# Second layer's norm and first attention projection as one block, and the first convolution's weight product ahead of its aggregation

### What is the reference?

```python
# layer 0: two graph convolutions, dinv = rsqrt(degree)
x = x @ W
norm = dinv[src_l] * ew_l * dinv[dst_l]
out = segment_sum(norm[:, None] * x[src_l], dst_l)
return out + b                     # relu between the two
...
# the attention of layer 0, dots = k^T v per head, over all nodes
out = einsum('bhnd,bhde->bhne', q, dots) / n
return einsum('bnf,cf->bnc', out, Wout) + bout
...
# layer 1: graph attention, first its projection
h = (x @ W).reshape(n, H, C)
es = einsum('nhc,hc->nh', h, a_src)[src]
ed = einsum('nhc,hc->nh', h, a_dst)[dst]
...
# the two layers
xn = _layernorm(x, axis=-1)
x = x + _L0_gnn_ref(xn, ...) + _L0_mix_ref(xn[None], ...)[0]
x = x + _L0_ffn_ref(_layernorm(x, axis=-1)[None], ...)[0]
xn = _layernorm(x, axis=-1)
x = x + _L1_gnn_ref(xn, ...) + _L1_mix_ref(xn[None], ...)[0]
x = x + _L1_ffn_ref(_layernorm(x, axis=-1)[None], ...)[0]
```

### What was edited?

The prologue loads `L0_gnn_W1`. For 49 of its 52 batches TensorE also transposes one block of normed rows, and multiplies it by the weights; ScalarE norms the rows one by one, copies both results out of PSUM, and the product stands in `acc` in place of the rows; `table[0]` holds it, scaled. Behind `conv0` one block, `stage_border`, takes the place of the fold and the dense stage: VectorE scales by `dinv` and adds the bias, ScalarE applies relu and scales, TensorE folds the small matrices beside that. `stage_norm_project` takes the place of `stage_layernorm` and `stage_gat_project`: its loads of rows and of weights are issued at its start on two queues, statistics are taken by groups of 7 blocks, and norm, transposes (straight from `xn`), product and copies go on block by block. The 256 columns are copied from PSUM by ScalarE where VectorE did it before. `stage_layernorm`, `stage_mix0_fold`, `led`, `project_rows`, `stage_gcn_dense` and `stage_gat_project` are gone. `iota`, hot tiles, the aggregations and all later stages are the same.

```diff
+def stage_prologue(nc, k, edges, tile_last, tile_src, steps_dst, x, w, acc, xn, table, to_clear):
...
+                sp.dma_start(w_sb[:, :, :], w.rearrange("(c p) n -> p c n", p=P)).then_inc(w_there, 16)
...
-                dve.wait_ge(normed, NB)
+                dve.wait_ge(projected, NB)
                 for b in range(DVE_GROUPS * CG):
-                    nc.vector.tensor_scalar(acc[:, b, 0:D], xn[:, b, :], k.dinv[:, b:b + 1], None, ALU.mult).then_inc(scaled, 1)
+                    nc.vector.tensor_scalar(acc[:, b, 0:D], acc[:, b, 0:D], k.dinv[:, b:b + 1], None, ALU.mult).then_inc(scaled, 1)
...
+                def turn_rows(b):
+                    pe.wait_ge(normed, b + 1)
+                    if b >= 2:
+                        pe.wait_ge(projected, b - 1)
+                    for c in range(2):
+                        last = nc.tensor.transpose(psC[:, b % 2, c * P:(c + 1) * P], xn[:, b, c * P:(c + 1) * P], k.ident[:, :])
+                    last.then_inc(xt_turned, 1)
+                def project(b):
+                    pe.wait_ge(xt_copied, b + 1)
+                    for c in range(2):
+                        last = nc.tensor.matmul(psC[:, b % 2, D:2 * D], xt[:, b % 2, c * P:(c + 1) * P], w_sb[:, c, :], start=(c == 0), stop=(c == 1))
+                    last.then_inc(made, 1)
...
                 for n in range(BATCHES):
                     g = n // per
+                    if n < NB:
+                        turn_rows(n)
...
                     last.then_inc(histed, 1)
+                    if n < NB:
+                        project(n)
...
+                def normalise(b):
+                    nc.scalar.activation(xn[:, b, :], acc[:, b, 0:D], ACT.Identity, scale=rstd[:, b:b + 1], bias=lower[:, b:b + 1]).then_inc(normed, 1)
+                AHEAD = 6
+                per = P // BATCH
                 act.wait_ge(normable, 1)
-                for g in range(SG):
-                    for b in range(g * CG, (g + 1) * CG):
-                        nc.scalar.activation(xn[:, b, :], acc[:, b, 0:D], ACT.Identity, scale=rstd[:, b:b + 1], bias=lower[:, b:b + 1]).then_inc(normed, 1)
-                    move(g)
-                    if g:
-                        move_turned(g - 1)
-                move_turned(SG - 1)
+                for b in range(AHEAD):
+                    normalise(b)
+                for n in range(BATCHES):
+                    if n < NB:
+                        act.wait_ge(xt_turned, n + 1)
+                        nc.scalar.activation(xt[:, n % 2, :], psC[:, n % 2, 0:D], ACT.Copy).then_inc(xt_copied, 1)
+                    if n + AHEAD < NB:
+                        normalise(n + AHEAD)
+                    if n % per == 0 and n:
+                        move(n // per - 1)
+                    if n % per == 7 and n > per and n // per - 1 < TAIL_GROUP:
+                        move_turned(n // per - 1)
+                    if n < NB:
+                        act.wait_ge(made, n + 1)
+                        act.wait_ge(normed, n + 1)
+                        nc.scalar.activation(acc[:, n, 0:D], psC[:, n % 2, D:2 * D], ACT.Copy).then_inc(projected, 1)
+                move(SG - 1)
+                for g in range(TAIL_GROUP, SG):
+                    move_turned(g)
...
-                act.wait_ge(normed, NB)
+                act.wait_ge(projected, NB)
                 for b in range(DVE_GROUPS * CG, NB):
-                    nc.scalar.activation(acc[:, b, 0:D], xn[:, b, :], ACT.Copy, scale=k.dinv[:, b:b + 1]).then_inc(scaled_act, 1)
+                    nc.scalar.activation(acc[:, b, 0:D], acc[:, b, 0:D], ACT.Copy, scale=k.dinv[:, b:b + 1]).then_inc(scaled_act, 1)
...
+def stage_border(nc, k, acc, bias, table, wq, wout_t):
...
+        with nc.Block() as block:
+            @block.sync
+            def _(sp):
+                sp.dma_start(b_sb[:, :], on_all(bias)).then_inc(b_there, 16)
+                sp.dma_start(wo_sb[:, :, :], wout_t.rearrange("(g p) c -> p g c", p=P)).then_inc(w_there, 16)
+                sp.dma_start(wq_sb[:, :, :], wq.rearrange("(g p) c -> p g c", p=P)).then_inc(w_there, 16)
+                for g in range(NG):
+                    sp.wait_ge(scaled, (g + 1) * CG)
+                    sp.dma_start(in_blocks(table)[:, g * CG:(g + 1) * CG, :], acc[:, g * CG:(g + 1) * CG, 0:D]).then_inc(stored, 16)
+                sp.wait_ge(stored, 16 * NG)
+            @block.vector
+            def _(dve):
+                dve.wait_ge(b_there, 16)
+                for b in range(NB):
+                    nc.vector.scalar_tensor_tensor(out=acc[:, b, 0:D], in0=acc[:, b, 0:D], scalar=k.dinv[:, b:b + 1], in1=b_sb[:, :],
+                                                   op0=ALU.mult, op1=ALU.add).then_inc(biased, 1)
+            @block.scalar
+            def _(act):
+                for b in range(NB):
+                    act.wait_ge(biased, b + 1)
+                    nc.scalar.activation(acc[:, b, 0:D], acc[:, b, 0:D], ACT.Relu, scale=k.dinv[:, b:b + 1]).then_inc(scaled, 1)
+                    if b == 3 * CG:
+                        act.wait_ge(made, 4)
+                        nc.scalar.activation(a1[:, :, :], pa[:, :, :], ACT.Copy).then_inc(copied, 1)
+                    if b == 5 * CG:
+                        act.wait_ge(folded, 1)
+                        nc.scalar.activation(k.mix[:, :, :], pm[:, :, :], ACT.Copy).then_inc(kept, 1)
+            @block.tensor
+            def _(pe):
+                pe.wait_ge(w_there, 32)
+                for g in range(4):
+                    nc.tensor.matmul(pa[:, g, :], k.dots[:, g, :], wo_sb[:, g, :], start=True, stop=True).then_inc(made, 1)
+                pe.wait_ge(copied, 1)
+                for c in range(2):
+                    for g in range(4):
+                        last = nc.tensor.matmul(pm[:, c, :], wq_sb[:, g, c * P:(c + 1) * P], a1[:, g, :], start=(g == 0), stop=(g == 3))
+                last.then_inc(folded, 1)
...
+def stage_norm_project(nc, k, x_from, acc, w, w_t, a_cols, heads, esd, table, pair_table, node_dram, mixer, xn_dram):
+    H = heads
+    W = D // H + 2
+    W2 = D + 2 * H
+    ALL = W2 + INNER1
+    PO = 4
+    AHEAD_STATS, AHEAD_ROWS = CG + 5, 5
+    with ExitStack() as ctx:
...
+            @block.sync
+            def _(sp):
+                for g in range(NG):
+                    sp.dma_start(acc[:, g * CG:(g + 1) * CG, 0:D], in_blocks(x_from)[:, g * CG:(g + 1) * CG, :]).then_inc(x_there[g], 16)
+                for g in range(NG):
+                    b = slice(g * CG, (g + 1) * CG)
+                    sp.wait_ge(normed, (g + 1) * CG)
+                    sp.dma_start(in_blocks(xn_dram)[:, b, :], xn[:, b, :]).then_inc(mixer.xn_stored, 16)
+                    if g:
+                        sp.wait_ge(kept, g * CG)
+                        sp.dma_start(in_blocks(table)[:, b.start - CG:b.start, :], acc[:, b.start - CG:b.start, 0:H * W]).then_inc(stored, 16)
+                sp.wait_ge(finished, NB)
+                sp.dma_start(in_blocks(pair_table), esd[:, :, :]).then_inc(stored, 16)
+                sp.wait_ge(kept, NB)
+                sp.dma_start(in_blocks(table)[:, NB - CG:NB, :], acc[:, NB - CG:NB, 0:H * W]).then_inc(stored, 16)
+                sp.wait_ge(stored, 16 * (NG + 1))
+                sp.wait_ge(mixer.xn_stored, 16 * NG)
...
+                def statistics(b):
+                    dve.wait_ge(x_there[b // CG], 16)
+                    then(nc.vector.bn_stats(stats[:, b % CG, :], acc[:, b, 0:D]))
+                def roots(g):
+                    n = g % 2
+                    settle()
+                    if g >= 2:
+                        dve.wait_ge(normed, (g - 1) * CG)
+                    group_moments(nc, dve, v, c, stats, mean[:, n, :], raw[:, n, :], t[:, n, :])
+                    then(nc.vector.tensor_scalar(square[:, n, 0:CG], raw[:, n, :], 1e-5, None, ALU.add))
+                    settle()
+                    then(nc.vector.reciprocal(t[:, n, :], square[:, n, 0:CG]))
+                    settle()
+                    then(nc.vector.tensor_tensor(t[:, n, :], t[:, n, :], raw[:, n, :], ALU.mult))
+                    settle()
+                    nc.vector.tensor_scalar(square[:, n, CG:2 * CG], t[:, n, :], float(D), 1e-24, ALU.mult, ALU.max).then_inc(squared, 1)
+                def inverse(g):
+                    n = g % 2
+                    dve.wait_ge(rooted, g + 1)
+                    then(nc.vector.reciprocal(root[:, n, :], dev[:, n, :]))
+                    settle()
+                    sharpen_inverse_root(nc, dve, v, c.n, square[:, n, :], root[:, n, :], spare[:, n, :])
+                    c.n += 4
+                    settle()
+                    then(nc.vector.tensor_copy(mixer.rn[:, g * CG:(g + 1) * CG], root[:, n, CG:2 * CG]))
+                    nc.vector.scalar_tensor_tensor(out=lower[:, n, :], in0=mean[:, n, :], scalar=-1.0, in1=root[:, n, 0:CG],
```

(182 more changed lines are left out.)

209 lines of the change are left out of this document (11 added, 198 removed).

### What does the profiler show before the change?

How to read it: one execution, slowest core, us unless ns; L and a number is a source line. 1 busy time by engine, 2 the same in 40 slices (tenths; PEclk the granted TensorE clock), 3 DMA queues, 4 the chain that set the end, 5 groups by cost and what they waited for, 6 DMA issues and landing times. The chain is left out here.

```text
span 6549.0 us, 83147 instructions
## 1 busy us (share of the span) xinstructions
PE 4479.6 (68%) x16388; PEld 3012.2 (46%) x16389; DVE 3943.3 (60%) x13248; ACT 2282.8 (35%) x7991; POOL 3610.3 (55%) x3642
## 2 busy tenths in 40 slices
PE   2477777655555676996557777775366666678798
PEld 2355555444444464664324444443244444434566
DVE  9655566455555564334467777777478788765110
ACT  1233333100000022221157777775345455533222
POOL 0477777357777722221567777753777777600232
PEclk5688888777777787998767777776667776788899
DMA  3333333233333332323554444432544444432221
GB/s 133 108 110 110 111 111 111 74 104 104 104 103 103 103 101 90 80 68 87 160 157 117 115 115 117 115 97 65 116 127 129 129 128 128 113 121 76 64 34 27
DMA packets 409516, 681.61 MB, mean 104 GB/s; under 512 B 88120, under 2 KB 292388, under 8 KB 407665
## 3 DMA queue, kind: packets, MB, share of 16 engines
q0 software_dynamic: 181552, 458.16, 26.8%
q1 hardware_dynamic: 213536, 213.17, 10.4%
q10 hardware_dynamic: 14112, 6.90, 0.5%
HBM read 557.34 MB, written 108.96 MB: 102 GB/s over the span
## 5 line engine op out<-in xcount | busy, mean ns | idle before, releaser
L2043 POOL DMA_INDIRECT gat_rows<-table,src_idx x1664 | 1648.0, 990 | 598.2 <-issue 446.4
L157 POOL DMA_INDIRECT conv_rows<-table,tile_src x1568 | 1500.6, 957 | 813.3 <-issue 469.4
L2106 PE MATMUL gat_bank<-gat_rows,gat_hot 128*128 128x264 f32 (+1 forms) x3328 | 1319.0, 536 | 554.1 <-DVE acc L1975 378.2
L191 PE MATMUL conv_part<-conv_rows,conv_hot 128*128 x3328 | 1090.5, 496 | 695.6 <-POOLq L150 630.7
L191 PEld LDWEIGHTS conv_part<-conv_rows,conv_hot 128*128 128x128 f32 x3328 | 820.7, 255 | 974.0 <-issue 817.7
L228 DVE TENSOR_TENSOR acc<-acc,conv_part 128x256 f32 x1664 | 701.4, 421 | 843.9 <-PE conv_part L191 719.7
L2106 PEld LDWEIGHTS gat_bank<-gat_rows,gat_hot 128*128 128x128 f32 x3328 | 759.7, 256 | 896.4 <-DVE acc L1975 575.2
L2150 ACT ACTIVATE gat_rows<-gat_rows 128x64 f32<-128x64 f32 (+1 forms) x4160 | 1164.4, 366 | 0.1
L1975 DVE TENSOR_TENSOR acc<-acc,gat_bank 128x264 f32 (+1 forms) x1664 | 703.1, 423 | 370.9 <-PE gat_bank L2106 216.6
L215 DVE TENSOR_SCALAR conv_hot<-iota,lane,weight 128x128 f32<-128x128 f32 x1664 | 448.0, 358 | 5.7 <-PEq L91 5.7
L1413 ACT ACTIVATE mid_xt<-mid_pt 128x512 f32<-128x512 f32 x49 | 29.1, 596 | 1089.6 <-PE mid_pt L1250 1089.4
(11 more groups left out here) (560 smaller groups left out, 5950.1 us busy)
## 6 DMA issues: line engine op xcount, KB each, us to landing
gat_rows<-table,src_idx POOLq DMA_INDIRECT x1664
conv_rows<-table,tile_src POOLq DMA_INDIRECT x1568, 2.8
experts_w<-in_L_ffn_w SPq DMA_DIRECT2D x16, 1024.0 KB
table<-acc SPq DMA_DIRECT2D x14, 896.0 KB, 8.3
xn_rows<-xn SPq DMA_DIRECT2D x14, 896.0 KB, 4.2
gat_rec<-record SPq DMA_DIRECT2D x52, 160.2 KB
experts_x<-slots SPq DMA_DIRECT2D x8, 1032.0 KB
slots<-prep_zeros SPq DMA_DIRECT2D x8, 1024.0 KB
```

What stands on the lines that cost most here:

```text
L157: nc.gpsimd.indirect_dma_start(out=rows[:, t % RINGT, :], out_offset=None, in_=table, in_offset=bass.IndirectOffsetOnAxis(ap=k.tile_src[:, ...
L191: nc.tensor.matmul(part[j % BANKS][:, 0:D], hot[:, h, j, :], rows[:, bass.ds(slots[j], 1), :].rearrange("p a d -> p (a d)"), start=True, s ...
L2043: nc.gpsimd.indirect_dma_start(out=rows[:, s % SLOTS, :], out_offset=None, in_=table, in_offset=bass.IndirectOffsetOnAxis(ap=k.src_idx[:, ...
L2106: nc.tensor.matmul(bank[s % BANKS][:, 0:ROW], hot[:, s // G % 2, s % G, :], rows[:, s % SLOTS, :], start=True, stop=True).then_inc(multipl ...
```

### How fast was the old version?

| | |
|---|---|
| time, median of 3 runs | 6550.4 us (6547.23 to 6562.23) |
| the profiled execution's own time | 6550.68 us |
| its span in the trace | 6549.0 us |
| PE (TensorE) busy | 4479.6 us, 68% |
| PEld (weight load) busy | 3012.2 us, 46% |
| DVE (VectorE) busy | 3943.3 us, 60% |
| ACT (ScalarE) busy | 2282.8 us, 35% |
| POOL (GpSimd) busy | 3610.3 us, 55% |
| mean granted TensorE clock | 0.785 of full speed |

### Did it help?

| | before | changed |
|---|---|---|
| time, median | 6553.48 us (6547.23 to 6562.23) | 6452.51 us (6445.6 to 6458.15) |
| the profiled execution's own time | 6550.68 us | 6458.15 us |
| its span in the trace | 6549.0 us | 6456.4 us |
| mean granted TensorE clock | 0.785 | 0.794 |

What follows compares the result with a forecast made beforehand. The change acts where stages stand alone between barriers, with TensorE, ScalarE or VectorE bounding each. The terms 7 - 60 - 48 = -101 us, with 4 us given back, make 6453 us, 8 times in 10 between 6428 and 6482 us.

Steps and rivals of the forecast that it cites:

- its three places: Prologue, stretch behind the first aggregation, and second layer's norm and projection: changes of +7, -60 and -48 us.
- The stretch behind the first aggregation: From the first aggregation's end to the next gather: 37 us would remain of 97, 60 us less.
- The scalings: In the block behind the first aggregation, 49 on ScalarE at 0.49 us each, 24 us.
- The prologue: Hot-tile loop, bound by VectorE: most of the added TensorE work hides under it, 7 us more.
- two bounds for TensorE's work there: Prologue loop: TensorE takes 105 us if the clock rises, 159 us if it doesn't, against 150 us.
- The 7 us for slow batches at the start: Prologue loop: 7 us added for slow batches at the start and hand-overs between engines.
- The strongest rival: Prologue batches run serially, 93 us more, and the second layer's block loses its gain: about 6583 us; chance of slower 0.03.
- The second layer's block: Norm and projection in one block: 111 us instead of 159, 48 us less.
- The lead-in: Second layer's block: products start once weights and first norm are there, about 22 us in.
- The 49 row blocks: Second layer's block: TensorE 75 us at about 1.5 us each, taken as 80 because VectorE is nearly as full.
- New waits: Whole kernel, no place named: 4 us of the summed gain given back.

### Why was the prediction right, and which of its terms were off?

The forecast was 6453 us with a range from 6428 to 6482: 101 us of gain, of which 4 were given back, off the 6550.4 us known then. The kernel took 6452.5 us, 101 us less than the 6553.5 us of before measured beside it. The mechanism was right in its three places, but that the number is right to 1 us is luck: the prologue came out 6.2 us and the stretch behind the aggregation 3.6 us better than forecast, the second layer's block 7.6 us worse, and the reference moved by 3 us.

**Main cause.** The larger part of the gain is that the first layer's weight product left a stage of its own, where TensorE was the bound, for the prologue, where VectorE was. In the old stage TensorE was busy 28.0 of 30 us once it ran (1310 to 1340 us of its trace). In the hot-tile loop TensorE was busy 42.6 of 144.4 us; with the product it was busy 113.7 of 145.2 us, and the loop grew by 0.8 us. Behind the first aggregation 96.9 us became 33.4. With only this half of the change the kernel took 6500.1 us against 6554.3. The rest is the second layer: norm, loads, staging and product one after the other took 158.6 us, the one block 118.2; with only that half the kernel took 6514.0 us. No run takes that half apart, so how much of its 40 us comes from the overlap, from the staging copies that are gone or from the copies that moved to ScalarE is not shown.

**The stretch behind the first aggregation: forecast 37 us, measured 33.4.** The list of what remains was right: bias load, 49 scalings on ScalarE, two copies of the fold, last store. The bias was there 4.9 us after its issue (5 forecast), the fold's copies took 1.6 us and a wait of 1.25 (2 forecast), and the gather began 5.6 us after the last scaling (6 forecast). The scalings were sized at 24 us, by 0.49 us each; 22 of them took 8.88 us, so the 49 took 19.8 us. This is the term of the sum that was mis-sized: the mean of one includes its overlap with the next. The row it was read from had it as well: 21 operations of 493 ns busy only 8.5 us, 0.405 us each. The Trainium skill, ScalarE: Activation LUTs, in the section What ACT_TABLE_LOAD costs, gives the overlap of successive activations as about 93 ns; here it is 493 - 405 = 88 ns, so the trace agrees. With the fold put back as a stage of its own this stretch took 44.7 us, 11.3 more, and the kernel 6464.6 us, 12 more, so about 52 of the 63.6 us belong to the dense stage.

**The prologue: forecast +7 us, measured +0.8.** The forecast had two bounds for TensorE's work there: 105 us if the clock rose, 159 if it stayed at half. It came out at 113.7 us with a mean granted clock of 0.78, between the two levels and nearer to the upper one. Hand-overs cost next to nothing: TensorE runs the batch's own small products between the transposes and the weight product of a block, and that covers ScalarE's copy (from 70 to 200 us the product's weight loads waited for it 4.0 us in all, 0.2 us at most). The 7 us for slow batches at the start was the mis-sized term: in the loop's first 14 us VectorE lost 0.6 us of busy time, and from 80 to 200 us nothing, at its 2.7 us a batch. The strongest rival, transposes, copies and product of a block in series at the low clock, would have needed the loop 93 us longer; it isn't seen, as the loop grew by 0.8 us. With the product computed twice, the clock went to 0.97 and the loop still grew by only 5.2 us, so there was room for more than was moved. The Trainium skill, TensorE: Matmul & The Clock Gate, in the section What's actually happening, says that the clock has two states, set by how busy the engine has been. The traces of the loop agree: a granted clock of 0.50 with 42.6 us busy, 0.97 with 137.2, and a mix between.

**The second layer's block (statistics, norm, transposes and projection of each row block): forecast 111 us, measured 118.2.** The lead-in was 20.7 us (22 forecast), in which the rows' load and eleven small loads ran side by side and kept the DMA engines busy throughout (a mean busy share of 1.01). The 49 row blocks took 84 us (80 forecast), and from there to the first gather it was 13.5 us (9 forecast), 12.0 of them behind VectorE's last operation. TensorE's rate was read rightly, 1.54 us a row block at full clock. The forecast added 5 us to TensorE's 75 because VectorE would be nearly as full, and that is the step that failed here: VectorE was busy only 51.6 of the 84 us. The excess came from the slow start (the first two products took 3.0 and 2.4 us, at the low clock) and from the order of work on ScalarE, which stood up to 2.3 us for a group's variance with the copy that TensorE needed behind it. A group of 7 row blocks took 12.07 us for that where 7 times 1.54 are 10.8. With the root taken one row block later TensorE's wait for that copy fell from 4.5 to 1.8 us in 60 us, and the block took 114.6 us; what is left of the wait then stands behind VectorE's inverse of the root.

**New waits: 4 us allowed without a named cause, not to be told from nothing.** The stages that the change doesn't touch were 10.6 us longer in the changed kernel's trace than in that of before, 6.7 of them in the attention layers and the tail. But 8.4 us of that is the choice of the two traced executions, 5.6 us above the one median and 2.8 below the other. The three changed stretches make 103.2 us and the medians 101.0, so about 2 us remain, in an interval of about 11 either way. Something may still stand behind it. With only the second layer changed, the two attention layers took 2479.1 us against 2478.6 before; with only the first layer changed, 2493.8; and in all five kernels with the first layer's change they took 5 to 15 us more than in the two without. Whether that is a trace's scatter or an effect of the change's first half stays open.

### What carries over to other kernels?

Look for a stage that another engine bounds while TensorE is mostly idle, and move a dense product there, if the algebra allows it (here a sum of rows times a matrix is a sum of rows already multiplied). Size it at both clock levels against TensorE's idle time there, and remember that the clock may rise with the work, as here from 0.50 to 0.78, and to 0.97 with the product twice. For a row of many like operations take busy time divided by count (405 ns here), not the mean of one (493 ns). When stages are fused into one pipeline, check each in-order engine for a rare long wait, such as a group's square root, that stands ahead of a copy that the bound engine needs; and when you move it, look where the wait went.

### What did the runs show of the hardware that was not expected?

In the prologue's loop, work added to TensorE was cheaper than what was there. The changed kernel's 196 matmul instructions of the product took 70.0 us at a mean clock of 0.78, and 392 took 99.3 us at 0.97: the second half cost 29 us of TensorE's time, and 5.2 us of the loop. The same 196 had taken 53.3 us in the old dense stage, at a clock of 0.91:

```profile
L652 PE MATMUL dense_po<-dense_out_w,dense_xt 128*128 128x256 f32 x196 | 53.3, 397 | 0.0
```

An engine that was busy 78% of a stretch (113.7 of 145.2 us) between small waits had not been granted the full clock all the time. Within that stretch the clock didn't go by the busy time either: it was 0.88 from 110 to 140 us, with 22.7 of 30 us busy, and 0.76 from 140 to 200 us, with 49.2 of 60 (at a higher clock the same work also takes less time).
